# Layer-1 cross attention: steps of six score tiles instead of four, and the place of the transposed maxima

**Profile.** One profiled execution on the slowest core, in us unless ns is written; L12 is line 12 of the kernel. 1 busy time (PEld: TensorE's weight loads), 2 busy tenths in 40 slices (PEclk: granted clock), 3 DMA queues, 4 the chain that ended last, 5 costly groups with the idle time before them and its releaser, 6 DMA issues.

```text
span 234.4 us, 4335 instructions; the slowest of 8 cores (231.7 to 234.4 us)
## 1 busy us (share of the span) xinstructions
PE 217.9 (93%) x1702; PEld 178.5 (76%) x1702; DVE 132.1 (56%) x325; ACT 118.8 (51%) x247; POOL 30.8 (13%) x49
## 2 busy tenths in 40 slices
PE   7599989999999999889999999999999799999991
PEld 6597778879988879788996686557777599868580
DVE  0339977668678665413236839999930535052534
ACT  3345676637737744607443821066688523037562
POOL 3025810110000000290004005600000000000000
PEclk9979999999999999999999999999999999999996
DMA  5982799920000000203433328940000000000000
GB/s 89 284 207 43 270 332 337 364 88 1 3 0 0 0 3 0 63 10 65 71 73 68 65 39 274 300 147 3 3 3 3 1 3 1 0 0 3 0 0 17
DMA packets 9238, 18.95 MB, mean 81 GB/s; under 512 B 1946, under 2 KB 6402, under 8 KB 8706
## 3 DMA queue, kind: packets, MB, share of 16 engines
q1 hardware_dynamic: 9218, 18.68, 28.5%
HBM read 16.35 MB, written 0.10 MB: 70 GB/s over the span
## 4 chain that ended last, share of the span: by engine, by line
PE 68%; DVE 17%; ACT 5%; DMA 4%; POOL 2%; issue 2%; SPq 0%; DVEq 0%; POOLq 0%; ACTq 0%
PE ps L415 12%; PE ps L506 10%; PE ps L483 7%; PE ps L492 6%; PE ps L740 4%; PE ps L726 4%; DMA early<-in_wq 4%; DVE wide L1218 3%; PE ps L438 3%; PE ps L861 2%; PE ps L805 2%; PE ps L693 2%; PE ps L571 2%; PE ps L405 2%; PE ps L590 2%
## 5 line engine op out<-in xcount | busy, mean ns | idle before, releaser
L977 ACT ACTIVATE pt<-ps 128x384 fp32r<-128x384 f32 (+5 forms) x48 | 23.7, 501 | 25.2 <-PE ps L492 25.0
L506 PE MATMUL ps<-pt,split 128*128 128x384 f32 (+5 forms) x144 | 35.9, 362 | 0.6 <-DVE pt L1239 0.6
L1239 DVE TENSOR_TENSOR pt<-ps,pt 128x384 fp32r<-128x384 f32 (+5 forms) x48 | 27.2, 570 | 11.3 <-ACT pt L977 11.2
L483 PE MATMUL ps<-split,qr 128*128 128x512 f32 (+3 forms) x117 | 31.9, 399 | 0.8 <-DVE negmin L1218 0.6
L1066 ACT ACTIVATE wide<-ps 128x400 f32<-128x400 f32 (+1 forms) x48 | 21.1, 505 | 17.7 <-PE ps L726 17.4
L1218 DVE CUSTOM_DVE_ANT_0 wide<-ps,bias 128x512 f32<-128x512 f32 (+3 forms) x39 | 24.6, 653 | 6.5 <-PE ps L483 6.4
L506 PEld LDWEIGHTS ps<-pt,split 128*128 128x128 f32 (+1 forms) x144 | 24.0, 189 | 4.4 <-DVE pt L1239 2.2
L492 PE MATMUL ps<-ident,wide 128*128 128x128 f32 (+1 forms) x156 | 25.0, 273 | 0.7 <-ACT wide L970 0.7
L1350 DVE TENSOR_REDUCE negmin<-ps 128x1 f32<-128x512 f32 (+5 forms) x42 | 24.8, 646 | 0.9 <-PE ps L693 0.8
L492 PEld LDWEIGHTS ps<-ident,wide 128*128 128x128 f32 (+1 forms) x156 | 19.3, 137 | 5.3 <-issue 1.4
L483 PEld LDWEIGHTS ps<-split,qr 128*128 128x128 f32 (+1 forms) x117 | 19.7, 185 | 4.4 <-issue 1.6
(11 more groups left out here) (209 smaller groups left out, 320.0 us busy)
## 6 DMA issues: line engine op xcount, KB each, us to landing
early<-in_gu SPq DMA_DIRECT2D x4, 688.0 KB, 8.9
early<-in_w SPq DMA_DIRECT2D x2, 1024.0 KB, 14.2
wqkv<-in_qkv SPq DMA_DIRECT2D x2, 768.0 KB, 15.5
split<-bias SPq DMA_DIRECT2D x32, 45.1 KB
early<-in_down SPq DMA_DIRECT2D x2, 640.0 KB, 11.7
early<-in_wq SPq DMA_DIRECT2D x1, 1024.0 KB, 8.4
early<-in_wo SPq DMA_DIRECT2D x1, 1024.0 KB, 11.9
wgate<-in_wgate SPq DMA_DIRECT2D x2, 512.0 KB, 10.5
```

Source lines behind the costliest of these rows:

```text
L483: last = pe.matmul(dst, w[:, col:col + m], v[:, k0:k1], start=i == 0, stop=i == 2)
L506: last = pe.matmul(ps[:, 6, 0:w], lh[0:kr, c, :], rh[0:kr, tt % RING, 0:w], start=c == 0 and i == 0, stop=c == CHUNKS - 1 and i == 2)
L977: act.activation(pthi[0:kr, tt % RING, 0:w], ps[0:kr, 3 + tt % RING, 0:w], ACT.Copy).then_inc(a["pt_hi"], 1)
L1239: dve.tensor_tensor(ptlo[0:kr, tt % RING, 0:w], ps[0:kr, 3 + tt % RING, 0:w], pthi[0:kr, tt % RING, 0:w].bitcast(FP32), ALU.subtract).then ...
```

**Starting point.**

- time, median of 3 runs: 235.76 us (235.53 to 235.78)
- the profiled execution: 236.46 us, its slowest core's span 234.4 us
- TensorE busy: 217.9 us, 93% of the span
- VectorE busy: 132.1 us, 56%
- ScalarE busy: 118.8 us, 51%
- score tiles (L726): 48, 15.7 us busy
- score pieces (L693): 39, 16.0 us busy
- their maxima (L1350): 42, 24.8 us busy, 646 ns each
- weighted sums (L740): 384 records, 10.7 us busy
- exponentials (L1066): 48, 21.1 us busy, 505 ns each

**Computes.**

```python
# S = 100 tokens, 1444 context rows, NH = 16 heads, CHD = 8
ci = rms_norm(hidden_states, ln_post_cross_w)
cq = heads(ci @ cq_w, NH, CHD)
ck, cv = split(encoder_outputs @ ckv_w)            # per head
scores = einsum('bhqd,bhkd->bhqk', cq / sqrt(CHD), ck)
p = softmax(scores, axis=-1)
cctx = einsum('bhqk,bhkd->bhqd', p, cv)
hidden_states = hidden_states + cctx @ cdense_w
```

**Patch.** A step has six tiles instead of four, so there are eight steps instead of twelve, and the ring of probabilities holds twelve tiles instead of eight. The transposed maxima are placed by tile, three behind the tile whose piece completes a round's maxima. Worked out from the constants, those of rounds 1, 2 and 3 stand behind tiles 10, 19 and 28 (before: 10, 22 and 30); the small remainder's stand behind tile 3 (before: 2).

```diff
-STEP1 = 4
+STEP1 = 6
 RING1 = 2 * STEP1
 WIDE1 = 27
+NEG_LAG = 3
...
-        NEG_STEP = {}
+        NEG_TILE = {}
         for r in range(1, ROUNDS):
-            done = next(t for t in range(TILES1) if pieces_by(t) > LAST1[r])
-            NEG_STEP[done // STEP1 + 1] = r
+            NEG_TILE[next(t for t in range(TILES1) if pieces_by(t) > LAST1[r]) + NEG_LAG] = r
...
                         st1_tile(t)
                         for n in pieces1(t):
                             s1_piece(n)
-                        if i == STEP1 - 2 and p_ == 0:
+                        if t == NEG_LAG:
                             neg1_rest()
-                        if i == STEP1 - 2 and p_ in NEG_STEP:
-                            neg1(NEG_STEP[p_])
+                        if t in NEG_TILE:
+                            neg1(NEG_TILE[t])
...
-                for i in range(STEP1):
-                    for n in pieces1(STEP1 * p_ + i):
+                for t in range(STEP1 * p_, STEP1 * (p_ + 1)):
+                    for n in pieces1(t):
                         s1_max(n)
-                    if i == STEP1 - 2 and p_ == 0:
+                    if t == NEG_LAG:
                         neg1_rest_out()
-                    if i == STEP1 - 2 and p_ in NEG_STEP:
-                        neg1_out(NEG_STEP[p_])
+                    if t in NEG_TILE:
+                        neg1_out(NEG_TILE[t])
```

**Outcome.** The kernel needs nearly the same time, 0.37% more.

The changed kernel took 235.98 us, the kernel before 235.43 us on the same chips (medians of 20 runs each). The ratio is 1.0037, 95% interval 1.0019 to 1.0055, so about 0.9 us more. It compares the means of the fast runs, which are 236.22 and 235.35 us when one slow run of the kernel before, at 260.44 us, is left out; the medians alone differ by 0.55 us.

A forecast was written before the change was run, and what follows sets the result against it. TensorE was taken to bound the kernel, with VectorE's maxima sharing the bound in this stage. The terms -0.4 - 0.3 + 0.4 + 0.4 summed to +0.1 us: 235.9 us, range 235.2 to 236.9.

The forecast's parts named there:

- no difference: Whole kernel: the time stays within 0.2% of the kernel before; chance 0.48, against 0.2 faster and 0.32 slower.
- the rival in which TensorE waits in full for the last maxima and for the copy ahead of the third denominator while VectorE gains nothing: Strongest way to a slower end: both new waits fully open, 0.8 us more, 236.7 us; chance of any slower end 0.32.
- VectorE's maxima share the bound up to the last maximum, TensorE alone sets the pace behind it: Stage: VectorE almost never idle until about 171 us; after the last maximum closes at 171.07 us, TensorE alone sets the pace.
- A boundary between score tiles and sums costs 0.2 us: TensorE's step boundaries: about 0.2 us each, paid out only behind the last maximum, three instead of five, so 0.4 us saved.
- Fewer pauses may end VectorE's work 0.3 us sooner: VectorE's maxima in the stage: fewer pauses may end its work sooner, counted as 0.3 us saved.
- The transposes of the earlier rounds stay covered: Transposed maxima before the last round: their lags stay covered by pieces that wait for the same maxima; no cost counted.
- TensorE stands 0.4 us for round 3's maxima at tile 28: Last round's transposes, moved from tile 30 to 28: no weighted-sum block precedes them after the last maximum; TensorE stands about 0.4 us.
- The first two denominator matmuls cover most of the copy that the third needs: End of the stage: the third denominator matmul follows its round at once, but two earlier ones cover most of the copy.
- Two weighted sums move into the stretch that TensorE bounds, 0.4 us: Twelve score tiles instead of eight precede the first weighted sum, so 0.4 us of TensorE work moves to TensorE-bound time.

**Why the prediction held the time but missed the loss.**

Forecast was 0.1 us more, or 235.9 us, in the middle of "no difference". Measured were 235.98 us, 0.37% more (0.19 to 0.55%), and in the stage itself, from the start of the first score tile to that of the last denominator matmul, 0.76 us more. That the time came so near is in part luck: the forecast started from 235.76 us, the median of three runs, and twenty runs gave 235.43. The size of the loss came out near the rival in which TensorE waits in full for the last maxima and for the copy ahead of the third denominator while VectorE gains nothing (0.8 us above the forecast), but that too only by half for its reasons: the second wait cost 0.36 us, the first 0.16, and 0.35 us came from an addition on VectorE that the prediction left unpriced.

**The main cause.** Two kinds of work that were moved along with the steps now make an engine wait, and the boundaries that the longer steps save are worth little where TensorE waits for VectorE's maxima anyway. The loss of 0.76 us comes apart, by runs that put one thing back at a time: the new places of the transposed maxima cost 0.51 us (0.35 of it those of round 2, moved from behind tile 22 to behind tile 19), the third denominator matmul directly behind the sums that it needs costs 0.36 us, and the longer steps by themselves earn 0.10 us. With both waits taken out the stage was 30.59 us, against 30.69 before and 31.45 changed. Why the steps earn so little was shown by halving the work of VectorE's maxima in both kernels: then the change made the stage 0.84 us shorter (29.18 to 28.34) instead of 0.76 us longer, though the wait at the third denominator is still in it. That turn of 1.60 us is more than four boundaries at 0.33 us: with VectorE at leisure the new places of the maxima may cost nothing either, which no run shows apart.

**VectorE's maxima share the bound up to the last maximum, TensorE alone sets the pace behind it: right for the kernel before.** Halved maxima shortened its stage by 1.51 us, all of it ahead of tile 24 (behind it 13.34 us and 13.35), and that of the changed kernel by 3.11 us. In the changed kernel TensorE also waits for ScalarE behind the last maximum, as told below.

**A boundary between score tiles and sums costs 0.2 us: too small.** A steady step took 1.75 us with four tiles and 2.46 with six, so a tile with its sum costs 0.355 us and a boundary 0.33 us. This erred against the change. The Trainium skill ("TensorEngine Tiling (Array Packing)", section "Tiling Modes") says that changing the tiling mode drains TensorE; the sums here use 128 by 32 tiles among whole 128 by 128 matmuls, so the 0.33 us agrees in kind, though no run here parts a drain from other costs.

**Fewer pauses may end VectorE's work 0.3 us sooner: this step failed.** Its pauses grew from 0.64 to 1.19 us and the last maximum closed 0.31 us later (19.60 us into the stage instead of 19.29). With the maxima's old places and steps of six the pauses were 0.70 us, and it closed only 0.04 us sooner (19.25): there is one pause fewer, two instead of three, but the longer of them is 0.48 us where it was 0.30.

**The transposes of the earlier rounds stay covered: this step failed too.** They were covered on TensorE. What wasn't priced is the addition of 0.54 us that follows each on VectorE. With round 2's at tile 19, four maxima of its step queued behind it, TensorE reached its sums late and VectorE ran dry behind them, for 0.49 us. With this one place put back to tile 22 that pause was gone, and the stage fell from 31.45 to 31.10 us.

**TensorE stands 0.4 us for round 3's maxima at tile 28: the mechanism was right, the size too large.** The wait is there (0.46 us ahead of the weight loads of these transposes, 0.20 ahead of their matmuls), but putting the place back behind a block of sums brought only 0.16 us. There TensorE stands for another thing, which the forecast left out: in a run of six, tiles 26 to 29 still share three banks and took 1.40 us at ScalarE's pace, where six steady ones took 1.29.

**The first two denominator matmuls cover most of the copy that the third needs: wrong.** The three took 1.02 us with the wait, 0.69 before, and with the third one put behind the next score tiles the stage was 0.36 us shorter. That copy is ScalarE's, of the round's sums out of PSUM, and ScalarE reaches it only behind the exponentials of the step; before, four score tiles and four more sums lay between.

**Two weighted sums move into the stretch that TensorE bounds, 0.4 us: right in kind.** At the start of tile 24, 18 sums are done instead of 20; at 0.17 us each (two more in a block: 1.17 us against 0.83) that is 0.34 us.

**What to carry to other kernels.**

Before lengthening the steps of two interleaved kinds of work, ask which engine bounds each stretch: a switch saved on an engine that waits for another is worth little there (0.05 us up to tile 24 here, with the maxima's places unchanged; 0.93 with VectorE's maxima halved in both kernels). Re-check what had been placed by the old step: here the additions had lain under a block of sums and the third denominator behind a later step, and both lost their cover. And when an instruction is placed by the time at which its operand is ready, price also what follows it on another engine, and what stands behind that in the engine's order: here an addition of 0.54 us on VectorE cost 0.35 us of the stage.

**What the runs showed of the hardware that was not expected.**

The stage is nearly exact: over the eight cores it spreads by 0.02 to 0.06 us in 31, and its first stretch took 8.87 to 8.89 us on every core in five executions of kernels with steps of six. The stretch ahead of it spreads by 1.3 to 6.4 us within one execution, and in the comparison of the two kernels nearly all runs of the kernel before lie between 234.6 and 236.3 us. A difference of 0.1 us can thus be read from one profiled execution where twenty timed runs resolve 0.4.

Exponentials of 128 by 400 that read PSUM last 0.51 us each but follow each other after 0.40 us (twelve in 4.94 us in the changed kernel). So six score tiles, which TensorE can issue in 1.29 us, need 2.5 us of ScalarE before their banks are free. A steady step of six takes TensorE 2.46 us, so ScalarE, which runs through these two steps without a pause, is by then nearly as much the bound.
